# Routed look-up of an audio tower: one matmul against a block-diagonal table, or two 64-row tiles of TensorE

### What does this kernel compute?

```python
topk_idx = jax.lax.top_k(masked, TOPK)[1]
weights = jnp.take_along_axis(original, topk_idx, axis=1) * ROUTE_SCALE
counts = jnp.bincount(topk_idx.reshape(-1), length=E)
flat_idx = topk_idx.reshape(-1)
routed_in = xf[flat_idx] * weights.reshape(-1, 1)
h = jax.nn.silu(_grouped_mm(routed_in, w1, counts)) * _grouped_mm(routed_in, w3, counts)
routed_out = _grouped_mm(h, w2, counts)
out = shared.at[flat_idx].add(routed_out)
```

### What was edited?

The look-up's single matmul, with 128 rows against the block-diagonal table of 256 columns, becomes two matmuls of 64 rows against 128 columns, one for each slot, on the upper and the lower half of the array. Each writes a PSUM bank of its own (4 and 5, or 6 and 7), and ScalarE reads both with one instruction. The block-diagonal copy, its clear and its two copies on GpSimd go.

```diff
-        tab, tab_diag, tab_13 = carve("tab", P, 2, HID), carve("tab_diag", P, 2, HID), carve("tab_13", P, HID)
+        tab, tab_13 = carve("tab", P, 2, HID), carve("tab_13", P, HID)
...
                 done(pool, "summed", at_tile(TILES - 1))
-                pool.memset(tab_diag[:], 0.0).then_inc(table_ready, 1)
...
                 pool.tensor_tensor(tab_13[:], tab[:, 0, :], tab[:, 1, :], ALU.mult).then_inc(table_ready, 1)
-
-                for s in range(2):
-                    half = slice(s * PAIRS, (s + 1) * PAIRS)
-                    pool.wait_ge(table_ready, 4 + s)
-                    pool.tensor_copy(tab_diag[half, s, :], tab[half, 0, :]).then_inc(table_ready, 1)
                 pool.wait_ge(table_ready, TABLE_READY)
...
-                act.activation(r_tanh[p][:, :, 0:HID], bank[4 + p][:, 0:2 * HID].rearrange("p (s n) -> p s n", s=2),
+                act.activation(r_tanh[p][:, :, 0:HID], psum[:, 4 + 2 * p:6 + 2 * p, 0:HID],
                                ACT.Tanh, scale=0.5).then_inc(S["rtanhed"], 1)
...
                 done(pe, "rtanhed", tile, 2)
-                pe.matmul(bank[4 + p][:, 0:2 * HID], pairs_wT[p][:], tab_diag[:].rearrange("p s n -> p (s n)"),
-                          start=True, stop=True).then_inc(S["looked"], 1)
+                for s in range(2):
+                    half = slice(s * PAIRS, (s + 1) * PAIRS)
+                    last = pe.matmul(bank[4 + 2 * p + s][:, 0:HID], pairs_wT[p][half, :], tab[half, 0, :],
+                                     start=True, stop=True, tile_position=(s * PAIRS, 0))
+                last.then_inc(S["looked"], 1)
...
-TABLE_READY = 6
+TABLE_READY = 3
```

### What did one profiled run look like?

One profiled execution on the slowest core, in us unless ns is written; L12 is line 12 of the kernel. 1 busy time (PEld: TensorE's weight loads), 2 busy tenths in 40 slices (PEclk: granted clock), 3 DMA queues, 4 the chain that ended last, 5 costly groups with the idle time before them and its releaser, 6 DMA issues.

```text
span 600.2 us, 10025 instructions
## 1 busy us (share of the span) xinstructions
PE 517.7 (86%) x2542; PEld 293.4 (49%) x2542; DVE 525.6 (88%) x1611; ACT 352.3 (59%) x710; POOL 274.8 (46%) x470
## 2 busy tenths in 40 slices
PE   0396977998899899989988998999899899987797
PEld 0133444556545654655565456546554645552453
DVE  5869997999999999999999999999999999975552
ACT  0226769667766676666676666766676574532131
POOL 0303245555545544654555555545544665541131
PEclk9999899999999999999999999999999999999599
DMA  8998998477766966796578668766966704000200
GB/s 328 319 323 282 301 264 242 170 183 246 240 210 167 276 219 192 185 287 202 181 222 260 200 160 272 235 194 175 286 215 181 202 2 167 10 9 15 79 0 1
DMA packets 39780, 115.57 MB, mean 193 GB/s; under 512 B 16833, under 2 KB 23313, under 8 KB 36369
## 3 DMA queue, kind: packets, MB, share of 16 engines
q1 hardware_dynamic: 39618, 115.23, 63.6%
q10 hardware_dynamic: 144, 0.13, 0.2%
HBM read 111.93 MB, written 3.09 MB: 192 GB/s over the span
## 4 chain that ended last, share of the span: by engine, by line
DVE 43%; issue 14%; PE 12%; DMA 10%; POOL 10%; ACT 7%; SPq 3%; DVEq 1%; ACTq 0%; POOLq 0%
DVE product L1293 16%; DMA xt<-in_x 5%; DVE bn L1331 5%; POOL offset L491 5%; DMA xx<-in_x 5%; POOL rstd L487 3%; DVE late L1395 2%; ACT L739 2%; DVE kb L1359 2%; PE psum L1082 2%; DVE mv L1336 2%; DVE max L1304 2%; PE psum L1091 1%; PE psum L1114 1%; DVE h L1352 1%
## 5 line engine op out<-in xcount | busy, mean ns | idle before, releaser
L1293 DVE CUSTOM_DVE_ANT_0 product<-xt,psum,wproj_row 128x256 f32<-128x256 f32 x384 | 161.4, 476 | 3.2 <-DMA xt<-in_x 1.4
L975 PE MATMUL psum<-mats,aT 128*128 128x512 f32 x288 | 141.2, 613 | 8.3 <-ACT aT L722 5.6
L664 ACT ACTIVATE xx<-xx 128x4096 f32<-128x4096 f32 x24 | 86.8, 3618 | 31.2 <-DMA xx<-in_x 31.2
L933 PE MATMUL psum<-xx,spread 128*32 128x512 f32 x768 | 87.4, 595 | 0.4 <-issue 0.4
L975 PEld LDWEIGHTS psum<-mats,aT 128*128 128x128 f32 x288 | 51.3, 191 | 70.1 <-issue 58.5
L958 PE MATMUL psum<-mats,stats 128*128 128x256 f32 x288 | 66.3, 380 | 0.8 <-DMA mats<-in_mats 0.6
L958 PEld LDWEIGHTS psum<-mats,stats 128*128 128x128 f32 x288 | 54.5, 190 | 10.0 <-ACT stats L691 1.1
L487 POOL TENSOR_TENSOR rstd<-ve,const 128x1 f32<-128x1 f32 x96 | 53.0, 552 | 7.5
L1304 DVE TENSOR_TENSOR max<-xt 128x2048 f32<-128x2048 f32 x24 | 55.7, 2319 | 0.0
L484 POOL TENSOR_TENSOR neg_mean<-mv,const 128x1 f32<-128x1 f32 x48 | 11.4, 238 | 89.9 <-DVE mv L1336 89.9
L933 PEld LDWEIGHTS psum<-xx,spread 128*32 128x32 f32 x768 | 22.7, 109 | 60.5 <-issue 60.5
(11 more groups left out here) (163 smaller groups left out, 1038.7 us busy)
## 6 DMA issues: line engine op xcount, KB each, us to landing
xx<-in_x SPq DMA_DIRECT2D x92, 512.0 KB, 9.6
xt<-in_x SPq DMA_DIRECT2D x22, 2048.0 KB, 7.9
pos<-in_L_tok_pos_emb SPq DMA_DIRECT2D x24, 128.0 KB, 8.2
tower_out<-h SPq DMA_DIRECT2D x23, 128.0 KB, 2.2
mats<-in_mats SPq DMA_DIRECT2D x1, 2828.0 KB, 17.5
xt<-in_x SPq DMA_DIRECT2D x4, 512.0 KB, 7.1
xt<-in_experts SPq DMA_DIRECT2D x1, 2048.0 KB, 9.6
weight<-expo SPq DMA_DIRECT2D x96, 2.0 KB, 6.4
```

Of the source, the lines that this page charges most:

```text
L664: act.activation(xx[p][:, 1, :], xx[p][:, 0, :], ACT.Square).then_inc(S["squared"], 1)
L933: last = pe.matmul(bank[0][s * BL:(s + 1) * BL, :], spread[:, s, j, :], xx[p][:, :, col:col + D], start=(j == 0), stop=(j == JR - 1), tile ...
L975: last = pe.matmul(to, aT[:, c, :], w[:, c, :], start=(c == 0), stop=(c == 1))
L1293: last = dve.tensor_tensor_reduce(out=product[:, j, :], in0=xt[p][:, c * D:(c + 1) * D], in1=wproj_p[:, 0:D], scale=1.0, scalar=wproj_b, o ...
```

### How long did it take before?

| | |
|---|---|
| measured | 602.8 us |
| the profiled execution | 602.21 us, span 600.2 us |
| busy over the span | PE 517.7 us (86%), DVE 525.6 us (88%), ACT 352.3 us (59%), POOL 274.8 us (46%) |
| 564.5 to 571 us (6.50 us) | PE busy 6.26 us, granted clock 0.61 |
| 571 to 591 us (20.00 us) | PE busy 20.00 us, DVE 10.34 us, ACT 7.12 us, POOL 7.72 us, granted clock 1.00 |

### What happened to the run time?

Run time went up by 2.2%.

The changed kernel took 615.53 us (median of 4 runs, 613.66 to 619.97), beside 602.89 us before: ratio 1.022, with a 95% interval of 1.0162 to 1.0278. It is slower by 12.6 us, where 601.2 us was forecast. The profiled execution took 614.44 us, span 612.4 us.

What follows compares the result with a forecast made beforehand. TensorE was taken to bound the last 24 steps: 0.26 + 0.37 + 0.37 = 1.00 us each, saving 1.5 us, plus some 0.1 us in the last look-up, from 602.89 to 601.2 us; 8 times in 10 between 598.9 and 604.2.

Steps and rivals of the forecast that it cites:

- the step of 1.06 us, with its terms: Last 24 steps, on TensorE: transposition, look-up and accumulation in turn, 0.26, 0.43 and 0.37 us, no other engine between.
- strongest rival: Look-up's row halves in turn: four passes of 0.11 us plus 0.10 us switch, 2.4 us more, 605.2 us; slower overall 0.21.
- the look-up's own gain: In each step, look-up start to accumulation start falls from 0.53 to 0.37 us, its two halves overlapping in part.
- The added switch of shape: Between transposition and look-up in each step: a new switch from full-array to half-array passes adds about 0.10 us.
- the saving of 1.5 us over the steps: Over the 24 steps: each takes 1.00 us, 0.06 us less, 1.5 us in all.
- TensorE alone sets the pace of the routed steps: In the last 24 steps ScalarE and VectorE have slack, so TensorE's saving goes nearly whole into the end.
- GpSimd's clear and copies: Ahead of the steps: over at 558.0 us, 6 us before TensorE began the first step; removing them is worth nothing.

### Why was the prediction wrong?

**The main cause: TensorE's clock doesn't come back for the routed steps.** In both kernels TensorE stands still for 5.2 us shortly ahead of the steps, its granted clock falls there, and it is 0.50 (1.2 GHz) when they begin. Before, it rose to 1.00 (2.4 GHz) after 5 us of steps. With the change it stayed at 0.50 through all 24 steps, 42.4 us, and into the last product: a step took 1.77 us and not 1.06, which made the steps 14.2 us longer and what follows 2.3 us longer; an earlier start of the steps in the profiled execution, by 4.3 us, took part of that back, and the medians differ by 12.6 us. With the first 8 steps left on the whole array and the row tiles used in the other 16, the clock rose, stayed at 1.00, and the kernel took 601.43 us, as much as before (ratio 0.9996, 0.9957 to 1.0036). So row tiles cost nothing where the clock is up; the loss is the clock.

The Trainium skill, "TensorE: Matmul & The Clock Gate", section "What's actually happening", says that the default state is throttled and that activity releases it; the trace agrees that TensorE begins the steps at the low level behind a pause, and shows that an engine that is busy 42.23 of 42.40 us in the profile can stay there.

**The step that failed first: the clock was taken as given.** The prediction read the step of 1.06 us, with its terms, from a stretch at clock 1.00 and carried all terms over as if the changed steps would run at that clock. It never asked what the change does to the rise, though the profile before showed 0.61 for the first 6.5 us of steps and 1.00 behind them. Neither its range of 598.9 to 604.2 us nor its strongest rival, row halves one after the other at 605.2 us, allowed for this.

**A second term was mis-sized: the look-up's own gain.** The prediction took the accumulation, whose two halves overlap in part, as the model of the new look-up, and put the look-up at 0.37 us from its start to that of the accumulation, in place of 0.53 us. Measured at full clock it is 0.43 us, so it saves 0.10 us and not 0.16 us. The added switch of shape, from the whole array to its two row halves, was put at 0.10 us and measured 0.09 us (transposition to look-up 0.25 us in place of 0.16). Together the step is 1.05 us and not 1.00: the saving of 1.5 us over the steps would have been about 0.2 us, 24 times 0.01, even with the clock up. The gain went into the switch. On switches the Trainium skill, "TensorEngine Tiling (Array Packing)", section "Key Properties", says: "Changing tiling mode (not just tile) drains the TensorE". The added 0.09 us fit that; that a drain is what takes them isn't shown.

**What was right.** TensorE alone sets the pace of the routed steps, before and after. GpSimd's clear and copies were worth nothing by the chain of waits, in which GpSimd doesn't stand in the 20 us ahead of the steps in either kernel. And the change does shorten a step's work at equal clock: 1.77 against 1.89 us where both ran at 0.50.

**What in the step keeps the clock low stays open.** TensorE works on the whole array for the transposition, on row tiles for the changed look-up and on column tiles for the accumulation. A step switches between these shapes twice before the change and three times after it. The runs showed this:

- Splitting the look-up into two banks on the whole array left the rise where it was, about 4 us into the steps (601.73 us).
- With half the look-up's columns on the whole array it came after 13 us in the profiled execution (599.2 us).
- The changed kernel with the accumulation moved to the whole array, two switches, had the rise after 20 us in the profiled execution (610.13 us). That edit also nearly doubled the accumulation, from 0.63 to 1.16 us at 0.50.
- The changed kernel with one more whole-array matmul behind the look-up, four switches, stayed low in both executions (645.59 us, mean clock 0.928 and 0.929).
- The kernel before with one added column tile in each step, four switches and no row tile, stayed at 0.50 for 66 us in one execution (642.41 us); the other took 614.88 us at a mean clock of 0.983, as high as the kernel before.

So the row tiles by themselves don't hold the clock down, and the amount of array work doesn't decide alone. Two readings are left, and no run parts them. By one it is the number of switches of shape in a step, with chance at the start of the steps, as one of two executions with four switches got the clock up. By the other it is row tiles beside column tiles in one step, which stayed low in all six executions that had both from the first step on. Both added matmuls ran on constants; whether that matters isn't shown. A row-tiled step with fewer switches and all else unchanged wasn't tried. What the trace of the changed kernel does show is that the clock could still rise: in the last product, 16 instructions of one shape, it went from 0.50 to 1.00 about 4 us behind the start.

### What carries over to other kernels?

Before a change is priced at a full-clock step, see at which granted clock its stretch begins and how long it takes to rise. Here 24 steps of short matmuls in mixed shapes behind a pause never got there, and each of a step's terms was 1.6 to 1.7 times as long (0.41, 0.73 and 0.63 us in place of 0.26, 0.42 and 0.37), also in work that wasn't changed. When a matmul is turned into tiles, count the switches of shape in the loop: here one more of them, at 0.09 us, ate the 0.10 us that the row tiles saved. If tiles are wanted in such a place, the first steps can stay on the whole array and bring the clock up, and the tiles can follow: with 8 such steps the kernel took 601.43 us, though the tiles gained nothing there.

### What was not expected of the hardware?

The same row-tiled steps held a clock of 1.00 for 16 steps and didn't raise one of 0.50 in 24. The kernel with a column tile added to each step ran with its mean clock at 0.925 in one execution and 0.983 in another, 27.5 us apart, with the same program. And 0.50 lasted up to 70 us with TensorE busy by the profile for nearly all of it. At that clock a matmul of 256 columns on the whole array took 0.85 us behind the transposition, and 1.15 us where row tiles or a column tile stood ahead of it: about 0.30 us more.
